# GpSimd instead of VectorE adds x to the eight halves of the last four batches

## The chip, the core and the metric

The kernel runs on one core of one Trainium2 chip. The metric is the time of one execution on the device in microseconds (us), as the median of several executions. Five engines matter: TensorE (PE, with its weight loads as PEld), VectorE (DVE), ScalarE (ACT), GpSimd (POOL) and SyncE (SP), which issues most of the DMAs. Each engine runs its own instructions in order, and engines wait for each other through semaphores.

## What is computed

The input `x` has 16 batches of 512 tokens with 128 channels. Cut to what matters:

```python
xn = layernorm(x)
s  = recurrent_block(xn)            # norm, projection, causal conv + scan, mixing, gate, + residual
f  = moe(xn)                        # 8 experts, top 2 of them for each token, hidden size 512
out = x + s * silu(f)
# moe: for each token, f = y[expert 1] + y[expert 2], each already weighted
```

The last line is what the change touches. For a token, the two weighted expert results are summed, SiLU is applied, the result is multiplied by `s`, and `x` is added.

## The kernel before, in words

**Tiles and stages.** 128 partitions hold 128 tokens each way; a batch is 4 groups of 128 tokens. Every token makes two (token, expert) pairs. GpSimd scatters the normalised tokens to a table in device memory sorted by expert (`sorted_x`), SyncE loads the table back in tiles of 128 rows, and TensorE runs 142 such tiles through the experts. GpSimd scatters each tile's result by an indirect DMA (line 645, `scatter_y`) into a second table, `y_tok`, ordered by token, with the two results of a token side by side. The recurrent block of one batch is computed in pieces beside each group of eight tiles; its result `s` is kept in the tile `xn` (function `x_of`).

**Two parts.** The batches are handled in two parts: the first twelve, and the last four (`FIN_IN` = 12 to `B` = 16). The first twelve batches are finished while the experts still run: `sum_pairs` on GpSimd (line 654), `final_silu` on ScalarE (line 834), `times_s` on VectorE (line 1361) and `add_x` on GpSimd (line 661), each over a whole batch of 128x512.

**The end.** The pairs of the last four batches are complete only when the last tile has been scattered. So, after the last tile, SyncE waits for all scatters (line 538), and loads the eight halves of these four batches, in order, into `dn_w`, which is free by then (`y_half_in`, line 480, 256 KB each; a half is 2 groups of 128 tokens, so 128x256 per expert result). The original `x` of these batches was loaded into `y01` earlier (`x_in`, line 495; tiles of `y01` show as `y` in the profile). Halves are called half 0 to half 7 below. For each of them:

- VectorE adds the two expert results (`sum_half`, line 1451) after its load has landed,
- ScalarE applies SiLU (line 893),
- VectorE multiplies by `s` (`result_half`, line 1458),
- VectorE adds `x` (`result_half`, line 1463), after a wait on the multiplication just before it,
- SyncE stores the half (`result_half_out`, line 487, 128 KB each).

VectorE's order is written out by hand: the sum of half 0, then in turn the sum of the following half, and the multiplication and addition of this half; last the multiplication and addition of half 7. SyncE issues the eight loads first and then the eight stores in order, each behind a wait for its result. GpSimd's last instruction is the indirect DMA of the last tile. All the operands of the four steps lie in SBUF.

Of the kernel before, what the change touches and what calls it, by code (L numbers as in the profile page):

```python
# [5 lines left out]
def recurrent_moe_block(nc, x, gamma, beta, in_w, in_b, dw_w, dw_b, log_decay, mix_w, mix_b,  # L6
                        out_w, out_b, w_route, w_gate, w_up, w_down, out):
    F32, F32R, I32, U32 = mybir.dt.float32, mybir.dt.float32r, mybir.dt.int32, mybir.dt.uint32
    ALU, ACT, AX = mybir.AluOpType, mybir.ActivationFunctionType, mybir.AxisListType

    P = 128
    B, T, D = x.shape
    H = in_w.shape[1] // 2
    K = dw_w.shape[1]
    E, _, HID = w_gate.shape
    TOPK = 2
    PAD = K - 1
# [51 lines left out]
    FIN_IN = PB0[-2]  # L69
# [4 lines left out]
    SLOTS = 4  # L74
# [14 lines left out]
    with ctx:  # L89
# [3 lines left out]
        def sem(name):  # L93
            return ctx.enter_context(nc.semaphore(name))
# [102 lines left out]
        def seg_at(s):  # L197
# [88 lines left out]
        s_xb = [sem(f"x_back_loaded_{n}") for n in range(SLOTS)]  # L286
        s_f0, s_fsi, s_f, s_fin = ([sem(f"{name}_{n}") for n in range(len(PARTS))]
                                   for name in ("ffn_summed", "ffn_silu", "ffn_times_s",
                                                "result_ready"))
# [73 lines left out]
        def x_of(b):  # L363
            return xn[:, bass.ds(b * S * REC, S * REC)] \
                .rearrange("p (j c) -> p j c", c=REC)[:, :, 0:D]

        def by_row(a):
            return a.rearrange("p (j d) -> p j d", d=D)
# [4 lines left out]
        def y_rows(b):  # L373
            v = dn_w[:, (b - FIN_IN) * BATCH_ROWS:(b - FIN_IN + 1) * BATCH_ROWS] \
                if b >= FIN_IN else y01[:, (b % SLOTS) * BATCH_ROWS:(b % SLOTS + 1) * BATCH_ROWS]
            return v.rearrange("p (j k d) -> p j k d", j=S, k=TOPK)

        def x_back(b):

            if b >= FIN_IN:  # L380
                return by_row(y01[:, (b % SLOTS) * BATCH_ROWS:(b % SLOTS) * BATCH_ROWS + T])
            return y_rows(b)[:, :, 1, :]

        def half(v, h):

            return v[:, h * S // 2:(h + 1) * S // 2]

        def half_nth(b, h):
            return 2 * (b - FIN_IN) + h + 1
# [159 lines left out]
        def _(pool):  # L549
# [18 lines left out]
            for n in range(len(PARTS)):  # L568
# [17 lines left out]
                                         in0=outw_raw, scalar1=0.5, scalar2=None, op0=ALU.mult))  # L586
            for raw, w in ((inw_scaled, inw[:, :, :]),
# [3 lines left out]
                                             op=ALU.subtract))  # L591
# [59 lines left out]
            def sum_pairs(b):  # L651
                pool.wait_ge(s_yb[b % SLOTS], 16 * (b // SLOTS + 1))
                v = y_rows(b)
                nc.gpsimd.tensor_tensor(out=v[:, :, 0, :], in0=v[:, :, 0, :], in1=v[:, :, 1, :],
                                        op=ALU.add).then_inc(s_f0[part_of(b)], 1)
# [14 lines left out]
            for q in range(QUADS):  # L670
# [6 lines left out]
                b = 2 * (q - FIN_QUAD)  # L677
# [3 lines left out]
                if 0 <= b < FIN_IN:  # L681
                    sum_pairs(b)
                    sum_pairs(b + 1)
            assert done == B * S * TOPK

        @block.scalar
        def _(act):
# [208 lines left out]
        def _(dve):  # L896
            V = nc.vector
# [556 lines left out]
            def result_half(b, h):  # L1454
                n = half_nth(b, h)
                dve.wait_ge(s_fsi[-1], n)
                v = half(y_rows(b), h)[:, :, 0, :]
                V.tensor_tensor(out=v, in0=v, in1=half(x_of(b), h), op=ALU.mult
                                ).then_inc(s_f[-1], 1)
                dve.wait_ge(s_xb[b % SLOTS], 16 * (b // SLOTS + 1))  # L1460
                dve.wait_ge(s_f[-1], n)
                r = half(x_back(b), h)
                V.tensor_tensor(out=r, in0=r, in1=v, op=ALU.add).then_inc(s_fin[-1], 1)  # L1463

            halves = [(b, h) for b in range(FIN_IN, B) for h in range(2)]
            sum_half(*halves[0])
            for this, following in zip(halves, halves[1:]):
                sum_half(*following)
                result_half(*this)
            result_half(*halves[-1])  # L1470

        @block.tensor
# [233 lines left out]
```

## Time and profile before

| | us |
|---|---|
| Median of 3 runs (641.16 to 641.47) | 641.34 |
| The profiled execution's own time | 641.24 |
| Its span in the profile | 639.2 |

| Engine | busy us | share of the span |
|---|---|---|
| PE | 584.6 | 91% |
| PEld | 507.2 | 79% |
| DVE | 515.4 | 81% |
| ACT | 403.0 | 63% |
| POOL | 385.5 | 60% |

The profile shows one execution. Busy time counts compute instructions and GpSimd's indirect DMAs. The span is 2.04 us shorter than the execution's own time; that part lies around the span and is not seen in the trace. The shares are means over the whole span, and the last 16 us look quite different from the rest: no TensorE work is left there.

### The profile page before, as it was taken

How to read it: one execution, taken by the hardware profiler on the slowest of the kernel's cores; microseconds unless marked ns; L12 is line 12 of the kernel's file. 1: busy time of each engine (PE TensorE's matmuls, PEld its weight loads, DVE VectorE, ACT ScalarE, POOL GpSimd, SP SyncE). 2: the span in 40 equal slices, each digit the busy share in tenths (PEclk: the TensorE clock that was granted, in tenths of full speed). 3: DMA queues.
4: the chain of work that ended last, by engine and by line, in shares of the span. 5: the costliest groups of instructions: out<-in, count | busy, mean ns of one | idle time of the engine just before them, and what ended most of it. 6: DMA issues, size and time to landing. Idle time of an engine off the chain costs nothing.

```text
span 639.2 us, 14419 instructions
## 1 busy us (share of the span) xinstructions
PE 584.6 (91%) x3610; PEld 507.2 (79%) x3611; DVE 515.4 (81%) x1165; ACT 403.0 (63%) x902; POOL 385.5 (60%) x352
## 2 busy tenths in 40 slices
PE   0986999999999999999999999999999999898970
PEld 0876788888888888888888888888888878786960
DVE  7779778798969788988787878878787878988535
ACT  3787567565656585757575756675766666564642
POOL 2377677767878768556566658534333445758660
PEclk9999999999999999999999999999999999999995
DMA  8992321222222212212121212111111422545546
GB/s 191 328 289 55 87 73 55 71 56 65 60 64 57 69 48 74 56 47 57 49 57 46 63 38 68 42 37 33 37 37 38 166 67 73 170 148 171 174 140 197
DMA packets 69045, 58.42 MB, mean 91 GB/s; under 512 B 10401, under 2 KB 59681, under 8 KB 68993
## 3 DMA queue, kind: packets, MB, share of 16 engines
q1 hardware_dynamic: 59840, 38.64, 22.6%
q0 software_dynamic: 9152, 19.13, 9.2%
q8 instruction: 27, 0.44, 0.3%
q14 instruction: 26, 0.20, 0.1%
HBM read 33.48 MB, written 24.26 MB: 90 GB/s over the span
## 4 chain that ended last, share of the span: by engine, by line
PE 60%; DVE 9%; issue 3%; ACT 1%; DMA 1%; POOL 0%; SPq 0%; DVEq 0%; POOLq 0%; ACTq 0%
PE bank L1666 14%; PE bank L1477 11%; PE bank L1479 11%; PE bank L1478 11%; PE bank L1656 7%; PE bank L1595 4%; DVE acc_gates L1293 3%; PE bank L1625 2%; DVE work L1431 1%; DVE vpad L1300 1%; DVE chl L1323 1%; PE bank L1549 1%; DMA dn_w<-y_tok 1%; DVE w_slot L1397 1%; DVE y L1463 0%
## 5 line engine op out<-in xcount | busy, mean ns | idle before, releaser
L645 POOL DMA_INDIRECT y_tok<-work,to_row x142 | 165.0, 1162 | 142.0 <-ACT work L849 116.5
L606 POOL DMA_INDIRECT sorted_x<-xn,rows x128 | 139.3, 1088 | 49.3 <-issue 38.1
L1293 DVE SCALAR_TENSOR_TENSOR acc_gates<-vpad,params,acc_gates 128x512 f32<-128x512 f32 (+1 forms) x192 | 157.9, 823 | 1.1
L1666 PE MATMUL bank<-dn_w,hid_t 128*128 x1136 | 150.5, 275 | 1.0 <-ACT work L849 0.7
L1666 PEld LDWEIGHTS bank<-dn_w,hid_t 128*128 128x128 f32 x1136 | 138.0, 192 | 1.8 <-issue 1.4
L1477 PE MATMUL bank<-gu_w,xhl 128*128 x284 | 126.8, 446 | 6.0 <-DVE work L1431 3.6
L882 ACT ACTIVATE hid_t<-bank 128x512 f32<-128x512 f32 x142 | 84.6, 596 | 71.5 <-PE bank L1656 69.9
L1431 DVE TENSOR_TENSOR work<-work,bank 128x512 f32<-128x512 f32 x142 | 97.0, 683 | 21.4 <-PE bank L1479 12.0
L1479 PE MATMUL bank<-gu_w,xhl 128*128 x284 | 112.7, 397 | 0.0
L1478 PE MATMUL bank<-gu_w,xhl 128*128 x284 | 111.7, 393 | 0.0
L1368 DVE TENSOR_TENSOR xhl<-bank,xhl 128x128 fp32r<-128x128 f32 x142 | 40.5, 285 | 67.0 <-ACT xhl L840 66.6
L875 ACT ACTIVATE work<-bank 128x512 f32<-128x512 f32 x142 | 84.7, 596 | 14.0 <-PE bank L1479 10.4
L840 ACT ACTIVATE xhl<-bank 128x128 fp32r<-128x128 f32 x142 | 38.8, 273 | 76.7 <-PE bank L1625 76.7
L1656 PE MATMUL bank<-ident,work 128*128 128x128 f32 x568 | 85.1, 272 | 0.1
L1656 PEld LDWEIGHTS bank<-ident,work 128*128 128x128 f32 x568 | 69.8, 140 | 17.6 <-issue 1.3
L1477 PEld LDWEIGHTS bank<-gu_w,xhl 128*128 128x128 f32 x284 | 53.9, 190 | 24.6 <-issue 14.9
L1479 PEld LDWEIGHTS bank<-gu_w,xhl 128*128 128x128 f32 x284 | 53.5, 188 | 12.1
L1478 PEld LDWEIGHTS bank<-gu_w,xhl 128*128 128x128 f32 x284 | 54.2, 191 | 5.4
L849 ACT ACTIVATE work<-bank,w_slot 128x128 f32<-128x128 f32 (+1 forms) x142 | 51.9, 366 | 4.2 <-PE bank L1666 3.0
L1625 PE MATMUL bank<-ident,work 128*128 128x128 f32 x142 | 39.2, 276 | 1.7 <-DVE xhl L1368 1.6
L1486 PE MATMUL bank<-ident,xn 128*128 128x128 f32 x64 | 17.4, 431 | 24.8 <-DMA out_bias<-in_L_attn_out_b_dram 14.4
L1300 DVE TENSOR_TENSOR_SCAN vpad<-params,vpad 128x512 f32<-128x512 f32 x32 | 38.9, 1216 | 0.0
(164 smaller groups left out, 910.4 us busy)
## 6 DMA issues: line engine op xcount, KB each, us to landing
work<-sorted_x SPq DMA_DIRECT2D x142, 66.5 KB, 2.0
y<-y_tok SPq DMA_DIRECT2D x12, 512.0 KB, 5.5
xn<-in_L_attn_x_dram SPq DMA_DIRECT2D x8, 512.0 KB, 6.9
y<-in_L_attn_x_dram SPq DMA_DIRECT2D x16, 256.0 KB, 3.2
out_dram<-y SPq DMA_DIRECT2D x12, 256.0 KB, 2.3
y_tok<-work,to_row POOLq DMA_INDIRECT x142
gu_w<-in_L_ffn_Wg_dram SPq DMA_DIRECT2D x8, 256.0 KB, 6.8
gu_w<-in_L_ffn_Wu_dram SPq DMA_DIRECT2D x8, 256.0 KB, 6.3
```

Of the source, the lines that this page charges most:

```text
L606: pool.indirect_dma_start(sorted_x[part_of(b)], bass.IndirectOffsetOnAxis(ap=rows[:, k, t:t + 1], axis=0), records[:, t, :], None).then_in ...
L645: pool.indirect_dma_start(y_tok[0 if t < PT0[1] else 1], bass.IndirectOffsetOnAxis(ap=to_row[:, t:t + 1], axis=0), y_ring[:, t % RING * D: ...
L875: act.activation(silu_h[:, k % 2, :], banks[GP][:, :], ACT.Silu).then_inc(s_fs, 1)
L882: act.activation(hid_t[:, (k - 1) % 2, :], banks[HT][:, :], ACT.Copy).then_inc(s_fht, 1)
L1293: V.scalar_tensor_tensor(out=a, in0=vpad[:, c, k:k + T], scalar=dww_c[:, c * K + k:c * K + k + 1], in1=a, op0=ALU.mult, op1=ALU.add).then_ ...
L1431: V.tensor_tensor(out=h, in0=h, in1=banks[UP][:, :], op=ALU.mult).then_inc(s_fh, 1)
L1477: mm(out_ps, stat[0], mov[0], start=start, stop=False)
L1478: mm(out_ps, stat[0], mov[1], start=False, stop=False)
L1479: return mm(out_ps, stat[1], mov[0], start=False, stop=stop)
L1625: nc.tensor.transpose(banks[XT][:, 0:P], x_slots[:, k, 0:D], ident[:, :]).then_inc(s_fx, 1)
L1656: last = nc.tensor.transpose(banks[HT][:, n * P:(n + 1) * P], silu_h[:, par, n * P:(n + 1) * P], ident[:, :])
L1666: last = mm(banks[YP][:, 0:D], hid_t[:, par, n * P:(n + 1) * P], dn_w[:, bass.ds(w + n * D, D)], start=(n == 0), stop=(n == HB - 1))
```

## The change

The addition of `x` for the eight halves leaves VectorE's list and goes to the end of GpSimd's list. It is written as the same 128x256 addition with the same operands, and each waits for the load of `x` and for the multiplication of its half. VectorE keeps sums and multiplications in the same order as before; the semaphore that SyncE's stores wait for (`s_fin`) is now raised by GpSimd.

```diff
@@ -682,6 +682,14 @@
             assert done == B * S * TOPK
+
+            for b in range(FIN_IN, B):
+                for h in range(2):
+                    pool.wait_ge(s_xb[b % SLOTS], 16 * (b // SLOTS + 1))
+                    pool.wait_ge(s_f[-1], half_nth(b, h))
+                    r = half(x_back(b), h)
+                    nc.gpsimd.tensor_tensor(out=r, in0=r, in1=half(y_rows(b), h)[:, :, 0, :],
+                                            op=ALU.add).then_inc(s_fin[-1], 1)
@@ -1457,10 +1465,6 @@
                 V.tensor_tensor(out=v, in0=v, in1=half(x_of(b), h), op=ALU.mult
                                 ).then_inc(s_f[-1], 1)
-                dve.wait_ge(s_xb[b % SLOTS], 16 * (b // SLOTS + 1))
-                dve.wait_ge(s_f[-1], n)
-                r = half(x_back(b), h)
-                V.tensor_tensor(out=r, in0=r, in1=v, op=ALU.add).then_inc(s_fin[-1], 1)
```

## Rows read from the trace of the kernel before

**Rows 1.** The page: length of the profiled span

```profile
span 639.2 us, 14419 instructions
```

**Rows 2.** Busy time of each engine from 630 to 635 us

```profile
core 0: us, PE busy (x) PEld busy (x) DVE busy (x) ACT busy (x) POOL busy (x), PEclk, DMA share, GB/s
...
630.00:635.00 5.00, 0.00 (x0) 0.00 (x0) 4.58 (x14) 1.67 (x4) 0.00 (x0) 0.50 0.68 222
```

**Rows 3.** Chain that ended last, 628 us to the end, by line

```profile
by line: DMA dn_w<-y_tok 36.3%; DVE y L1463 24.8%; DVE dn_w L1458 20.2%; DVE dn_w L1451 17.5%; issue 4.4%; DVEq L1461 1.2%
```

**Rows 4.** Timeline of the end (start, duration, engine, line, operation)

```profile
627.20 0.42 DVE L1458 TENSOR_TENSOR dn_w<-dn_w,xn 128x256 f32<-128x256 f32 x1
...
628.74 0.42 DVE L1451 TENSOR_TENSOR dn_w<-dn_w 128x256 f32<-128x256 f32 x1 [0.59 <-DMA dn_w<-y_tok]
629.08 0.42 DVE L1458 TENSOR_TENSOR dn_w<-dn_w,xn 128x256 f32<-128x256 f32 x1
...
629.60 0.42 DVE L1463 TENSOR_TENSOR y<-y,dn_w 128x256 f32<-128x256 f32 x1
629.94 0.42 DVE L1451 TENSOR_TENSOR dn_w<-dn_w 128x256 f32<-128x256 f32 x1
...
630.40 0.42 ACT L893 ACTIVATE dn_w<-dn_w 128x256 f32<-128x256 f32 x1 [0.79 <-DVE dn_w L1451]
...
635.94 0.42 DVE L1458 TENSOR_TENSOR dn_w<-dn_w,xn 128x256 f32<-128x256 f32 x1
636.47 0.43 DVE L1463 TENSOR_TENSOR y<-y,dn_w 128x256 f32<-128x256 f32 x1
```

**Rows 5.** DMA issues at 624.84 and 626.76 us (last column: us to landing)

```profile
dn_w<-y_tok SPq DMA_DIRECT2D x1, 256.0 KB, 4.6
...
dn_w<-y_tok SPq DMA_DIRECT2D x1, 256.0 KB, 5.3
```

**Rows 6.** Groups by line and shape, 600 to 640 us

```profile
L1431 DVE TENSOR_TENSOR work<-work,bank 128x512 f32<-128x512 f32 x6 | 4.1, 686 | 4.8 <-PE bank L1479 4.8
...
L661 POOL TENSOR_TENSOR y<-y 128x512 f32<-128x512 f32 x3 | 3.8, 1281 | 5.7 <-DVE y L1361 5.7
...
L1451 DVE TENSOR_TENSOR dn_w<-dn_w 128x256 f32<-128x256 f32 x8 | 3.4, 421 | 10.9 <-DMA dn_w<-y_tok 10.9
```

**Rows 7.** Timeline, DVE and POOL, 511 to 518 us

```profile
511.66 2.54 POOL L654 TENSOR_TENSOR y<-y 128x512 f32<-128x512 f32 x2
511.91 2.85 DVE L1323 TENSOR_TENSOR chl<-vpad,chl 128x512 fp32r<-128x512 f32 x1
...
517.75 0.68 DVE L1323 TENSOR_TENSOR chl<-vpad,chl 128x512 fp32r<-128x512 f32 x1
```

**Rows 8.** Timeline, DVE and POOL, 608 to 613.5 us

```profile
608.96 1.68 DVE L1381 TENSOR_TENSOR mask<-work,tile_code 128x8 f32<-128x8 f32 x1
...
609.32 1.28 POOL L661 TENSOR_TENSOR y<-y 128x512 f32<-128x512 f32 x1
...
612.27 1.28 POOL L661 TENSOR_TENSOR y<-y 128x512 f32<-128x512 f32 x1 [1.66 <-DVE y L1361]
...
612.75 0.69 DVE L1431 TENSOR_TENSOR work<-work,bank 128x512 f32<-128x512 f32 x1 [0.36 <-PE bank L1479]
```

**Rows 9.** Timeline, DVE and POOL, 536.7 to 541 us

```profile
536.71 1.78 DVE L1293 SCALAR_TENSOR_TENSOR acc_gates<-vpad,params,acc_gates 128x512 f32<-128x512 f32 x1
...
537.90 1.74 POOL L654 TENSOR_TENSOR y<-y 128x512 f32<-128x512 f32 x1
...
539.02 1.17 DVE L1293 SCALAR_TENSOR_TENSOR acc_gates<-vpad,params,acc_gates 128x512 f32<-128x512 f32 x1
...
539.60 1.73 POOL L654 TENSOR_TENSOR y<-y 128x512 f32<-128x512 f32 x1
```

**Rows 10.** Line 1293 over the whole span (ns, least/median/most)

```profile
L1293 DVE SCALAR_TENSOR_TENSOR acc_gates<-vpad,params,acc_gates x192: 734/744/2306, 85.5 to 578.0; 128x512 f32<-128x512 f32 x156, 128x512 f32 x36
```

**Rows 11.** GpSimd's groups by line and shape, whole span

```profile
L583 POOL TENSOR_SCALAR z<-acc_gates,params 128x512 f32<-128x512 f32 x1 | 1.6, 1573 | 11.4 <-DMA acc_gates<-in_L_attn_out_w_dram 11.4
...
L585 POOL TENSOR_SCALAR outw<-acc_gates 128x256 f32<-128x256 f32 x1 | 0.8, 848 | 0.1
```

## The prediction

> **What bounds the kernel now.** I read the page first, for the span [rows 1], and then only the stretch that holds the edit. The table of busy time by stretch shows that between 630 and 635 us TensorE and GpSimd do nothing, ScalarE is busy a third of the time, and VectorE nearly all of it: 4.58 of 5.00 us [rows 2]. The chain that ended last says the same of the path: up to 628.7 us it is a load of `dn_w`, and after that nothing but VectorE's three lines, the sum (1451), the multiplication (1458) and the addition (1463) [rows 3]. So here VectorE sets the end, and a shorter VectorE list can be worth time.
>
> The timeline gives the beat. The sum of half 2 starts at 628.74, behind its load; the next starts at 629.94, 1.20 later. In between, the multiplication starts 0.34 after the sum, the addition 0.52 after the multiplication (it waits for its result), and the next sum 0.34 after the addition [rows 4]. Each takes 0.42, but a next instruction that waits for nothing starts 0.34 after the one before. The last addition ends at 636.47 + 0.43 = 636.90.
>
> Is a load the next bound? Half 3's is issued at 624.8 and lands 4.6 later, at 629.4; half 7's is issued at 626.7 and lands 5.3 later, at 632.0 [rows 5]. That is about 0.65 per half, and the whole of it is in before VectorE reaches half 5. Loads allow a far faster beat than 1.20.
>
> **The change part by part.** Eight additions leave VectorE. Left alone, its beat would be one sum and one multiplication, 2 x 0.34 = 0.68. Eight additions appear on GpSimd, whose list is empty here, so nothing is queued behind their waits but the next additions; SyncE's stores wait for them. `x` was loaded long before, so that only the wait for the multiplication counts.
>
> *The cost of one addition on GpSimd (P).* The trace has the same addition at twice the size: 1.28 [rows 6]. At 128x256 there is no such row. If nothing of it were fixed, P would be 0.64. GpSimd's only arithmetic at both sizes is a one-input operation, 1.57 and 0.85 [rows 11], so fixed time is 0.85 x 2 - 1.57 = 0.12; with that in P, P = (1.28 - 0.12) / 2 + 0.12 = 0.70. The upper bound is the 0.85 of that shape as it stands. I take 0.70, since it is the same engine's own split between fixed and streamed time.
>
> *Do the two engines run beside each other?* This decides the case. At 511.91 a VectorE operation whose inputs both lie in SBUF takes 2.85, where the same line takes 0.68 elsewhere: it starts inside a pair of GpSimd additions (511.66 to 514.20) and ends 0.56 after the pair [rows 7]. At 608.96 an operation of only 8 columns takes 1.68 and ends 0.04 after a GpSimd addition [rows 8]. But line 1431, with one input in PSUM, runs beside a GpSimd addition in its usual 0.69 [rows 8, 6]. So a VectorE operation with two SBUF inputs and a GpSimd addition exclude each other, and both of VectorE's remaining operations here are of that kind. The additions leave VectorE's list, but not the resource that they share with it.
>
> *The price of a hand-over.* Two engines in alternation at 128x512 give it [rows 9]. GpSimd's 537.90 operation ends at 539.64; the VectorE operation that waited ends 0.55 later, at 540.19, though alone it takes 0.74 [rows 10]. GpSimd's next ends at 541.33, 1.14 after that, though alone it takes 1.28. At 538.49 and 539.64 it is 1.15. So 0.19 of VectorE's operation and 0.13 of GpSimd's are hidden in the wait. For half the columns, VectorE's part shrinks by 686 - 421 = 0.26 [rows 6]: a multiplication ends 0.55 - 0.26 = 0.29 after GpSimd, and P ends P - 0.13 = 0.57 after VectorE.
>
> *The sum.* In each half GpSimd ends; the next multiplication ends 0.29 later; the sum behind it is already queued and ends another 0.34 later; the addition, released by that multiplication about 0.04 after its end (the hop from sum to SiLU, 630.36 to 630.40 [rows 4]), waits for the sum and ends 0.57 after it. The beat is 0.29 + 0.34 + 0.57 = 1.20, the same as before. SiLU isn't in it: it is done 0.46 + 0.42 + 0.04 = 0.92 after its sum starts, and the multiplication comes about 1.2 after that.
>
> From start to end: half 0's multiplication runs at 627.20 [rows 4] and its addition is over by 628.4, before half 2's sum at 628.74. The multiplication of half 1 ends at 629.50. Half 3's sum starts at 629.08 + 0.34 = 629.42 (its load landed at 629.4) and ends at 629.84; addition 1 ends at 629.84 + 0.57 = 630.41. Additions 2 to 5 are four beats on, 635.21. Then multiplication 6 ends at 635.50, multiplication 7 at 635.84, addition 6 at 636.41, and addition 7 follows back to back. A pair of these takes 2.54 where one takes 1.28 [rows 7, 6], so the second costs 0.02 less than P: 637.09. Before it was 636.90, so the end moves by +0.19. What follows, a store behind a wait, is the same for either engine.
>
> The profiled execution took 641.24, 2.04 more than its span, and lies 0.10 under the median, 641.34. The sum is 641.24 + 0.19 = 641.43, or 641.5 against the median.
>
> The Trainium skill has figures for P: GPSIMD Engine Reference, 3.1, gives 4497 ns for an addition of 2048 columns. With this trace's 1.28 at 512 that is an estimate of 0.54 per 256 columns and P = 0.74, by which the end would move by 0.31 more, to 641.8; no row here shows the 128x256 addition.
>
> **The rivals.** *Faster: they run beside each other after all.* Then sums run at a beat of 0.68 from 628.74, the last starts at 632.14, multiplication 7 waits for SiLU (0.92) and ends at 633.06 + 0.42 = 633.48, and the last addition at 633.52 + 0.70 = 634.22, which is 2.68 sooner: 638.7. Stores keep up, as loads are over by 632.0 [rows 5]. For it speaks that VectorE has the shorter list and that line 1431 is undisturbed [rows 8]; against it, that each operation with two SBUF inputs shown in rows 7 to 9 is disturbed.
>
> *Slower: the hand-over hides nothing at this size.* With whole durations, a beat is 0.42 + 0.34 + 0.70 = 1.46, addition 1 ends at 630.54 and addition 5 at 636.38, multiplications 6 and 7 at 636.80 and 637.14, additions 6 and 7 at 637.84 and 638.52: +1.62, or 643.0. It is slower by more than 0.2% as soon as some 1.1 of the 1.43 us hidden in five multiplications (0.13 each here) and six additions (0.13 each) is lost. For it: most of an operation of half the size is fixed time and hand-over, and no row shows two such small ones in turn. Against it: the 8-column operation ended 0.04 after GpSimd [rows 8], so VectorE's start is hidden at any size.
>
> The Trainium skill, SBUF — State Buffer, "Who interferes with whom", speaks against this change as strictly as this rival: the first to issue holds the shared ports for the whole instruction, and the other fully blocks. Rows 7 and 8 agree that it blocks; rows 9 show a hand-over cheaper than whole durations.
>
> *GpSimd's own size.* The end contains P seven times. At 0.64 it is 0.42 sooner (641.1), at 0.85 it is 1.05 later (642.6); these belong to my case.
>
> **How the numbers follow.** The smallest difference that I count is 0.2%, 1.28 us, about what a measurement of this kernel can tell from no change. My case has 0.75 and lies within it from end to end: 641.1 to 642.6. The faster rival has 0.10, the slower one 0.15. Without parts of both, the range is 640.5 to 642.7: up to P's upper bound and a little beyond, and down to where each of the eleven hand-overs is 0.05 cheaper than the wide rows say (0.55 under 641.1). Faster by over 0.2%: 0.11; the same: 0.74; slower: 0.15.
>
> **What would show it.** In the changed profile, multiplications 2 to 6 should show 0.8 to 1.0 instead of 0.42, GpSimd's additions about 0.9 as shown and 0.7 for the last, VectorE's sums in a beat near 1.20, and the last addition end near 637.1. If multiplications stay at 0.42 and the beat is near 0.7, the exclusion doesn't hold here, and the prediction is wrong. If the beat is above 1.4, P or the hand-over was too low; the last addition, which nothing disturbs, tells P.

## The result and the profile after

The changed kernel takes 647.5 us (646.51 to 647.98, 4 runs), the kernel before 641.4 (641.16 to 641.47): the ratio is 1.009, 95% interval 1.0077 to 1.0104. That is 6.1 us slower, where 641.5 was forecast and 642.7 was the top of the range.

The span grew by 6.5 us (it was in [rows 1]):

```profile
span 645.7 us, 14419 instructions
```

The timeline of the end (sums are now line 1459, multiplications 1466, GpSimd's additions 691):

```profile
621.93 0.96 POOL L645 DMA_INDIRECT y_tok<-work,to_row  x1 [0.85 <-ACT work L857]
...
628.62 0.72 POOL L691 TENSOR_TENSOR y<-y,dn_w 128x256 f32<-128x256 f32 x1 [5.73 <-DVE dn_w L1466]
...
629.58 0.42 DVE L1459 TENSOR_TENSOR dn_w<-dn_w 128x256 f32<-128x256 f32 x1 [1.12 <-DMA dn_w<-y_tok]
...
631.58 0.41 DVE L1459 TENSOR_TENSOR dn_w<-dn_w 128x256 f32<-128x256 f32 x1
631.80 0.78 POOL L691 TENSOR_TENSOR y<-y,dn_w 128x256 f32<-128x256 f32 x1 [0.42 <-DVE dn_w L1466]
631.91 0.94 DVE L1466 TENSOR_TENSOR dn_w<-dn_w,xn 128x256 f32<-128x256 f32 x1
...
632.78 0.41 DVE L1459 TENSOR_TENSOR dn_w<-dn_w 128x256 f32<-128x256 f32 x1
633.00 0.77 POOL L691 TENSOR_TENSOR y<-y,dn_w 128x256 f32<-128x256 f32 x1 [0.43 <-DVE dn_w L1466]
...
636.60 1.45 POOL L691 TENSOR_TENSOR y<-y,dn_w 128x256 f32<-128x256 f32 x2 [0.43 <-DVE dn_w L1466]
```

Against [rows 4]: the beat from sum to sum is 1.20 here too (631.58 to 632.78), with multiplications at 0.94 instead of 0.42. The last addition ends at 636.60 + 1.45 = 638.05, which is 8.47 after half 2's sum; before it was 636.90 - 628.74 = 8.16. So the work itself ends 0.31 later by this measure. Half 2's sum came 0.84 later in this execution, most of it from the stretch before the last scatter (the last scatter starts at 621.93; before it was 621.21, as shown below), which the edit does not touch. Together that is 1.15 of the 6.5.

The rest is at the very end. What SyncE waited for:

```profile
SPq L487 <- POOL y L691: 7.4, 8, 1.6
SPq L89 <- PEq L89: 5.6, 1, 5.6
```

Line 89 is the `with` statement around all engines' programs; the instructions shown with its number are those with which the engines end. There SyncE now waits 5.6 us. The profile puts that down to PE, but PE had been done for almost 19 us: SyncE waits here for all engines, and the name given is not that of the last one. All instructions of line 89 show who was late. First the kernel before, with its last scatter, which the prediction did not look up; then the one after (rows of line 89: duration in ns three times, then the start):

```profile
621.21 0.96 POOL L645 DMA_INDIRECT y_tok<-work,to_row  x1 [0.85 <-ACT work L849]
...
L89 POOLq DRAIN  x1: 8623/8623/8623, 621.0 to 621.0; - x1
...
L89 SPq DRAIN  x1: 7/7/7, 639.0 to 639.0; - x1
```

```profile
L89 POOLq EVENT_SEMAPHORE  x2: 17/17/17, 645.5 to 645.6; - x2
...
L89 POOLq DRAIN  x1: 8582/8582/8582, 636.9 to 636.9; - x1
...
L89 SPq DRAIN  x1: 7/7/7, 640.1 to 640.1; - x1
```

GpSimd's list ends with an instruction that is in no line of its program, a drain. In both kernels it is over about 7.44 us after the last instruction of that program ends. Before, that was 622.17 + 7.43 = 629.60, hidden under the last loads and VectorE's first additions. After, it is 638.05 + 7.44 = 645.49, and SyncE, which had seen the last store at 640.1, waits for it. The drain counts as no busy time and stands in no group of the page, and so the page of before shows GpSimd as idle there.

The account: 0.31 (the work ends later) + 0.84 (this execution came late) + 5.37 (the drain is over 7.44 after the last addition, where before SyncE was through 2.07 after it) = 6.5.

### The profile page after: what moved, and what is told of

Read it like the earlier page. It is cut to its first block, busy times and chain, and to the rows that moved or that the text cites. A ratio compares the mean times of both kernels' runs of the same rounds, so it can differ in the third digit from the quotient of the medians.

```text
span 645.7 us, 14419 instructions
## 1 busy us (share of the span) xinstructions
PE 585.3 (91%) x3610; PEld 508.4 (79%) x3611; DVE 514.5 (80%) x1157; ACT 403.4 (62%) x902; POOL 392.1 (61%) x360
## 4 chain that ended last, share of the span: by engine, by line
PE 60%; DVE 9%; issue 3%; ACT 1%; DMA 1%; POOLq 0%; SPq 0%; DVEq 0%; POOL 0%; ACTq 0%
PE bank L1670 14%; PE bank L1481 11%; PE bank L1483 11%; PE bank L1482 11%; PE bank L1660 7%; PE bank L1599 4%; DVE acc_gates L1301 3%; PE bank L1629 2%; DVE work L1439 1%; DVE vpad L1308 1%; DVE dn_w L1466 1%; DVE chl L1331 1%; PE bank L1553 1%; DMA dn_w<-y_tok 1%; DVE w_slot L1405 1%
```

## The experiments

Theory 1 is the exposed drain. Theory 2 is that the additions themselves, by the shared port or by a late store, cost the time. The kernel before had medians of 641.20, 641.62 and 641.70 in the three sets of runs; ratios are against the kernel before of the same set, with 95% intervals; they are estimates and need not be the quotient of the medians.

**The drain taken away, after and before.** Both kernels, with

```diff
-        block = ctx.enter_context(nc.Block())
+        block = ctx.enter_context(nc.Block(no_gpsimd_drain=True))
```

> The changed kernel, with GpSimd's drain left out at the end of the program (the other engines still meet at a barrier). Theory 1, the drain is what was added: GpSimd's last addition ended at 638.05 us and its drain 7.44 us later, at 645.49, while the last store was done by about 640. Without the drain the end goes back to the stores, so 641.5 to 642.3. Theory 2, the additions themselves or the shared port make the loss: 647.5 stays. If part of each, between them.

> The kernel before, with GpSimd's drain left out. Theory 1: there the drain ended at 629.6 us, 9 us before the end, so nothing changes: 641.4 within 0.3. Rival: the drain costs time in the kernel before too (barrier, or by work on its queue while the tail runs), then it is faster by 0.5 or more.

Measured: after without the drain 641.85, ratio 1.0003 (0.9994 to 1.0013); before without it 641.41, ratio 0.9997 (0.9987 to 1.0007). GpSimd's last two additions and SyncE's wait at the end in the first of them:

```profile
636.58 1.45 POOL L691 TENSOR_TENSOR y<-y,dn_w 128x256 f32<-128x256 f32 x2 [0.43 <-DVE dn_w L1466]
...
SPq L89 <- PEq L89: 0.2, 1, 0.2
```

The additions end at 638.03 as in the changed kernel, and the wait of 5.6 is 0.2. The drain is the loss, as far as these runs can tell: the interval leaves at most 0.8 us (0.13%) for everything else. In the kernel before it was free.

**One late instruction on GpSimd, no addition.** The kernel before, and at the end of GpSimd's list

```diff
+            pool.wait_ge(s_f[-1], half_nth(B - 1, 1))
+            nc.gpsimd.memset(lane[:, :], 0.0)
```

> The kernel before, VectorE keeps all additions, and GpSimd only clears one column of a tile that nobody needs any more, after the last multiplication. Theory 1: the multiplication ends at 636.36, the memset by about 636.5, and the drain 7.44 later at about 643.9, so 4.7 to 4.9 above before: 646.2. Theory 2: no addition on GpSimd, no loss: 641.4.

Measured: 646.25, ratio 1.0078 (1.0059 to 1.0097). Its GpSimd row, and its drain:

```profile
635.86 0.10 POOL L687 MEMSET lane<- 128x1 f32 x1 [14.05 <-DVE dn_w L1461]
...
L89 POOLq DRAIN  x1: 7548/7548/7548, 635.8 to 635.8; - x1
```

An instruction of 0.10 us costs 5 us: the drain is over at 643.4, again 7.4 after it. Theory 2 falls: here VectorE does all additions.

**Fewer halves on GpSimd.** VectorE keeps the additions of the others (and, for its first one, waits until GpSimd's are done, so that results are counted in order):

```diff
-            for b in range(FIN_IN, B):
+            for b in range(FIN_IN, FIN_IN + 1):     # or FIN_IN + 2
                 for h in range(2):
                     pool.wait_ge(s_xb[b % SLOTS], 16 * (b // SLOTS + 1))
```

> GpSimd adds x to the first two halves only, VectorE to the other six. Theory 1: GpSimd's last addition ends at about 630.5 to 631.2, its drain about 638.5, before the stores are done at 639: 641.1 to 641.7, no loss. Theory 2, a cost for each addition on GpSimd: a quarter of 6.1, so 642.9.

> GpSimd adds x to the first four halves, VectorE to the last four. Theory 1 (the drain runs for 7.44 us behind GpSimd's last instruction): additions 0 to 3 end at about 633.1, the drain at 640.5, about 1.4 after the stores are done, so 642.5 to 643.2. If only the additions of the very end cost: 641.4, as with two halves. If each addition costs the same: half of 6.1, 644.4.

Measured: two halves 641.21, ratio 0.9999 (0.9989 to 1.0009); four halves 642.63, ratio 1.0021 (1.0012 to 1.0031). GpSimd's last addition and the drain with two:

```profile
629.13 0.72 POOL L691 TENSOR_TENSOR y<-y,dn_w 128x256 f32<-128x256 f32 x1 [0.77 <-DVE dn_w L1466]
...
L89 POOLq DRAIN  x1: 7892/7892/7892, 629.4 to 629.4; - x1
```

and with four, where SyncE was through at 638.8:

```profile
631.91 0.78 POOL L691 TENSOR_TENSOR y<-y,dn_w 128x256 f32<-128x256 f32 x1 [0.42 <-DVE dn_w L1466]
...
L89 POOLq DRAIN  x1: 8243/8243/8243, 631.9 to 631.9; - x1
...
L89 SPq DRAIN  x1: 7/7/7, 638.8 to 638.8; - x1
```

With two halves the drain is over at 637.3, before the stores, and nothing is lost. With four it is over at 640.1, 1.3 after SyncE. It is not the number of additions that costs but where the last one ends: 7.44 before the stores are done is the limit.

**The port.** The changed kernel without the drain, and a write that reads nothing in place of each addition (the addition of `x` is left out):

```diff
-                    nc.gpsimd.tensor_tensor(out=r, in0=r, in1=half(y_rows(b), h)[:, :, 0, :],
-                                            op=ALU.add).then_inc(s_fin[-1], 1)
+                    nc.gpsimd.memset(r, 0.0).then_inc(s_fin[-1], 1)
```

> As the changed kernel without the drain, but instead of each addition GpSimd writes zeros over the half (128x256), which reads nothing; the addition of x is left out. Exclusion theory (a GpSimd operation that reads holds up VectorE's two-input operations): multiplications go back from 0.94 to 0.42 us, sums to a beat of 0.68, and the last write ends about 2.5 to 3 us earlier than the last addition did: 639.0 to 639.6 (0.3 to 0.4% under before). Rival (the beat of 1.20 comes from the hop between the engines, or from GpSimd's issue): it stays near 1.2, and 641.4.

Measured: 639.02, ratio 0.996 (0.9947 to 0.9973). Multiplications and writes over the end, and two sums in turn:

```profile
L1465 DVE TENSOR_TENSOR dn_w<-dn_w,xn 128x256 f32<-128x256 f32 x8 | 3.4, 420 | 0.1
...
L691 POOL MEMSET y<- 128x256 f32 x8 | 2.5, 312 | 9.8 <-DVE dn_w L1465 9.8
```

```profile
630.60 0.42 DVE L1458 TENSOR_TENSOR dn_w<-dn_w 128x256 f32<-128x256 f32 x1
630.81 0.31 POOL L691 MEMSET y<- 128x256 f32 x1 [2.25 <-DVE dn_w L1465]
630.93 0.42 DVE L1465 TENSOR_TENSOR dn_w<-dn_w,xn 128x256 f32<-128x256 f32 x1
...
631.27 0.42 DVE L1458 TENSOR_TENSOR dn_w<-dn_w 128x256 f32<-128x256 f32 x1
```

The same hops between the same engines give a beat of 0.67, and multiplications of 0.42 beside a write (630.81 to 631.12), as soon as GpSimd's operation reads nothing. A write is also shorter than an addition, 0.31 against 0.72, but a multiplication that starts beside one is not held up at all. In the changed kernel the groups show the other side:

```profile
L691 POOL TENSOR_TENSOR y<-y,dn_w 128x256 f32<-128x256 f32 x8 | 6.1, 772 | 9.0 <-DVE dn_w L1466 9.0
L1466 DVE TENSOR_TENSOR dn_w<-dn_w,xn 128x256 f32<-128x256 f32 x8 | 5.9, 746 | 0.0
```

So the exclusion that the prediction read from [rows 7 to 9] is real in this stretch as well. This agrees with the Trainium skill, SBUF — State Buffer, "Who interferes with whom", by which a VectorE instruction with two SBUF inputs contends with a GpSimd instruction that reads SBUF, not with one that only writes it.

**What the drain does.** The changed kernel with one more drain, behind the last scatter, or before the last 14 or 62 of the 286 indirect DMAs (142 of line 645, 128 and 16 of the scatters into `sorted_x`):

```diff
             assert done == B * S * TOPK
+            nc.gpsimd.drain()
```

```diff
+                if q == QUADS - 4:      # or q == 20
+                    nc.gpsimd.drain()
                 scatter_y(q)
```

> The changed kernel with one more drain on GpSimd, right after the last scatter, where it runs under the loads. If a drain costs its 7.4 us each time: additions 0 and 1 wait for it (until about 630), and the last drain is exposed as before, 647.5 to 648.5. If the length is the work of clearing away the 286 indirect DMAs, done once: the last drain is short, and the end is 641.5 to 642.8.

> The changed kernel with one more drain on GpSimd, 14 indirect DMAs before the end (which stops GpSimd for about 8 us beside the last tiles, so its own time says nothing). Read is the length of the last drain behind the last addition. If it clears away the DMAs that were issued since the last one, one by one: 14 of 286, so 0.4 us, as good as none. If any new indirect DMA brings the whole price back: 7.4 us.

> The same with the extra drain before tile 80, 62 indirect DMAs before the end. If the last drain clears them one by one: 62 of 286 of 7.44, 1.6 us. If any new one brings the whole price: 7.4 us. A price that stops rising from some number on gives something between.

Measured: with the drain behind the last scatter 642.22, ratio 1.0011 (1.0001 to 1.0021); with 14 left 641.36 and with 62 left 644.62, one run each. The drains of the first of them (line 685 is the extra one), and the additions that waited behind it:

```profile
L685 POOLq DRAIN  x1: 8623/8623/8623, 622.1 to 622.1; - x1
...
L89 POOLq DRAIN  x1: 1202/1202/1202, 637.4 to 637.4; - x1
```

```profile
630.93 3.31 POOL L692 TENSOR_TENSOR y<-y,dn_w 128x256 f32<-128x256 f32 x4 [7.60 <-DVE dn_w L1467]
...
637.06 1.45 POOL L692 TENSOR_TENSOR y<-y,dn_w 128x256 f32<-128x256 f32 x2 [0.42 <-DVE dn_w L1467]
```

The extra drain ends at 630.8, 7.43 after the last scatter, and additions 0 to 3 run in a row behind it. The last drain starts at 637.38 by the chain of waits and ends at 638.58, 0.07 after the last addition. So the 7.44 us are not the price of a drain, but of what has gathered since the last one, and the eight additions count for next to nothing in it. With 14 and with 62 indirect DMAs behind the extra drain (last additions, start of the last drain on the chain, its length):

```profile
635.86 1.45 POOL L693 TENSOR_TENSOR y<-y,dn_w 128x256 f32<-128x256 f32 x2 [0.43 <-DVE dn_w L1468]
...
636.17 1.14 POOLq L89
...
L89 POOLq DRAIN  x1: 2359/2359/2359, 636.2 to 636.2; - x1
```

```profile
636.03 1.45 POOL L693 TENSOR_TENSOR y<-y,dn_w 128x256 f32<-128x256 f32 x2 [0.43 <-DVE dn_w L1468]
...
636.34 1.14 POOLq L89
...
L89 POOLq DRAIN  x1: 6287/6287/6287, 636.3 to 636.3; - x1
```

The drain is over 638.53 - 637.31 = 1.22 after the last addition with 14, and 642.63 - 637.48 = 5.15 with 62: about 0.08 us for each indirect DMA since the last drain. With all 286 that would be 23, and it was 7.44, so the price does not go on rising with the number; the expectation that shared 7.44 out over 286 (0.4 and 1.6) missed for that reason. The extra drains of the same two runs are two more points, behind 272 and 224 indirect DMAs (each with GpSimd's next row, whose idle time tells when GpSimd's last instruction before the drain ended):

```profile
L677 POOLq DRAIN  x1: 10553/10553/10553, 585.6 to 585.6; - x1
...
596.97 0.98 POOL L645 DMA_INDIRECT y_tok<-work,to_row  x1 [7.11 <-issue]
```

```profile
L677 POOLq DRAIN  x1: 18790/18790/18790, 387.9 to 387.9; - x1
...
407.81 0.96 POOL L645 DMA_INDIRECT y_tok<-work,to_row  x1 [8.05 <-issue]
```

They are over 596.2 - 589.86 = 6.3 and 406.7 - 399.76 = 6.9 us after it. So with many DMAs neither a price for each nor one fixed price fits: 272 cost less than 224, and both less than 286. What the drain is busy with is not shown by any run.

**A shorter VectorE list without GpSimd.** The kernel before, with each addition from the second on behind the following half's multiplication:

```diff
-                sum_half(*following)
-                result_half(*this)              # multiplication and addition
+                sum_half(*following)
+                result_half(*this)              # multiplication only
+                if n != 1:
+                    add_half(*halves[max(n - 1, 0)])
```

> The kernel before with all additions on VectorE, but from the second on each addition stands behind the following half's multiplication, so that it finds its own result ready. Theory: in before 0.52 of a beat of 1.20 is the addition waiting for the multiplication just in front; turned, the beat is 3 x 0.34 = 1.02, addition 0 stays in the gap before half 2, and the last addition ends at about 635.6 instead of 636.9: 639.9 to 640.3. Rival: the loads or the stores set the end, no change.

Measured: 640.43, ratio 0.9987 (0.9977 to 0.9997). Two sums in turn, and the last two additions:

```profile
629.23 0.42 DVE L1451 TENSOR_TENSOR dn_w<-dn_w 128x256 f32<-128x256 f32 x1
...
630.23 0.42 DVE L1451 TENSOR_TENSOR dn_w<-dn_w 128x256 f32<-128x256 f32 x1
...
634.59 0.76 DVE L1466 TENSOR_TENSOR y<-y,dn_w 128x256 f32<-128x256 f32 x2
```

The beat is 1.00, and the last addition ends at 635.35. It is faster than both kernels: against before by 1.2 us in the medians and 0.8 by the ratio, whose interval is just clear of 1. The 640.43 lies a little above the 639.9 to 640.3 that was expected.

On top of that, TensorE took the sums of halves 3, 5 and 7:

```diff
+            for n, bank in sorted(ON_PE.items()):          # halves 3, 5, 7
+                b, h = FIN_IN + n // 2, n % 2
+                pe.wait_ge(s_yb1[b % SLOTS], 16)
+                for k in range(TOPK):
+                    last = mm(by_row(bank[:, 0:T // 2]), ident[:, :],
+                              half(y_rows(b), h)[:, :, k, :], start=(k == 0), stop=(k == 1))
+                last.then_inc(s_ps, 1)
```

> As the turned order, and TensorE sums halves 3, 5 and 7 in PSUM by two products with the identity, which ScalarE's SiLU reads there. VectorE then has 0.85 per half in the mean. Theory: VectorE still sets the end, the last addition ends at about 634.6, which gives 638.9 to 639.5. Rival: TensorE's products at its slower clock come too late for SiLU and the end is that of the turned order, or later.

Measured: 641.58, ratio 0.9998 (0.9988 to 1.0007): the rival. TensorE's products, and the SiLU that waited for the last of them:

```profile
630.22 5.41 PE L1702 MATMUL bank<-dn_w,ident 128*128 128x256 f32 x12 [9.59 <-DMA dn_w<-y_tok]
...
635.67 0.38 ACT L901 ACTIVATE dn_w<-bank 128x256 f32<-128x256 f32 x1 [0.73 <-PE bank L1702]
```

Three sums take 5.41 us, 1.8 each, at a granted clock of 0.50 to 0.53, the 1.2 GHz level, after some 10 us without work. A sum costs VectorE 0.34. SiLU, and VectorE behind it, waited for TensorE. Whether the sums would have been in time at the higher level was not tested.

## Why the prediction was wrong

- **The bound and the loads: right.** The stretch, the beat of 1.20 and the loads' own pace were as read from [rows 2 to 5].
- **P, 0.70: right.** An undisturbed addition took 0.72. The estimate from the Trainium skill, GPSIMD Engine Reference, 3.1, was 0.74.
- **The exclusion and the hand-over: right.** Multiplications took 0.94 (0.8 to 1.0 was forecast), the beat was 1.20 (1.20), a multiplication ended 0.27 after GpSimd (0.29; 632.58 to 632.85), an addition 0.58 after VectorE's sum (0.57; 633.19 to 633.77), and the last addition ended 8.47 after half 2's sum; the forecast's 637.09 - 628.74 is 8.35. One term was too small and did no harm: from a multiplication's end to the addition's start it was 0.15 (632.85 to 633.00), not 0.04, but the addition would have had to wait for the sum anyway. So additions 2 to 5 show 0.77 to 0.78 instead of about 0.9. One row was weak evidence: the operation of 8 columns in [rows 8] starts 0.36 before the addition that it is said to have waited for. The faster rival, undisturbed VectorE, is refuted; without reads by GpSimd it was to be had (639.02). The slower rival, whole durations at each hand-over, is refuted by the beat. Its reason, that most of an operation of half the size is fixed time, does not fit [rows 6] either: VectorE's goes from 0.69 to 0.42 as the columns halve.
- **What failed** is a sentence said in passing: that GpSimd's list "is empty here, so nothing is queued behind their waits but the next additions", and with it "What follows, a store behind a wait, is the same for either engine". Both put at nothing, without a reason, what stands behind the additions: GpSimd's drain, over 7.44 us after the last of them, which the kernel before ran under the loads. For the same reason the indirect DMA of the last tile is not GpSimd's last instruction, as the section on the kernel before has it, but only the last of its program. In the kernel before, VectorE's own drain, 0.44 long at 636.5, fits under the last store; GpSimd's doesn't.
- **What it cost:** without the drain the changed kernel takes 641.85 (ratio 1.0003); 641.5 was forecast. The term left out is 5.4 us in the trace, and it could be seen in the trace of before, among the instructions of line 89.

## What to carry to other kernels

An engine's list doesn't end with its last computation. Before moving work to the end of an engine that seems idle, look at all instructions of its queue, also those that the page does not count as busy, and ask what comes after its last computation. Where GpSimd has issued indirect DMAs, let it end early, or drain it early under other work, and check that work moved to GpSimd doesn't read SBUF while VectorE runs two-input operations.

## What was not expected of the hardware

- GpSimd's drain behind indirect DMAs: 0.07 us behind the last instruction with none since the last drain, 1.22 with 14, 5.15 with 62, and 7.4 in each of eight kernels with all 286, whether its last instruction was an indirect DMA, an addition or a write of one column. Behind 224 it was 6.9 and behind 272 it was 6.3; why is open.
- A drain that follows an earlier one is short, so that the price can be paid where it is hidden: with an extra drain right behind the last scatter the changed kernel took 642.22 instead of 647.5, and with one 14 DMAs before the end 641.36, in one run.
